# Attention sums over a chunk's slots: from TensorE's identity matmuls to a reduction on VectorE

### Which function is being tuned?

```
for i in range(4):
    q = (h @ Wq.T + bq)[dst]; k = (h @ Wk.T + bk)[src]; v = (h @ Wv.T + bv)[src]
    alpha = sum(q * k, axis=-1) / 4                    # per edge and head
    ex = exp(alpha - segment_max(alpha, dst)[dst])
    a = ex / (segment_sum(ex, dst)[dst] + 1e-16)
    out = segment_sum(a * v, dst)
    x_r = h @ Ws.T + bs
    beta = sigmoid([out, x_r, out - x_r] @ Wbeta.T)
    h = layer_norm(beta * x_r + (1 - beta) * out + h)
    h = gelu(h @ W1.T + b1) @ W2.T + b2 + h
```

### What was edited?

VectorE reduces the nine slots itself, after a drain, straight into a total in SBUF (`running`), or, for a tile's last chunk, into the tile's place in `acc`. The nine identity matmuls of each chunk, ScalarE's copy at the end of each tile, the bank of PSUM and the semaphores between them are removed. The weighing no longer waits for TensorE.

```diff
@@ -194,6 +194,7 @@
         wv = sb("wv", [P, 2, CH + 1, HEADS * VW])
 
         acc = sb("acc", [P, G, HEADS * VW])
+        running = sb("running", [P, HEADS * VW])
         rden = sb("rden", [P, G, HEADS])
         tri = sb("tri", [P, G, 3, HID])
         gate = sb("gate", [P, 4, G])
...
@@ -877,6 +877,7 @@
                 nc.vector.tensor_copy(h_all[:, bass.ds(j * G, G), :], hs[:, :, :])
                 dve.drain()
 
+            nc.vector.memset(running[:, :], 0.0)
             first_inputs(0)
             first_sums(0)
             with dve.Fori(0, T // G - 1) as j:
...
@@ -903,7 +904,7 @@
                 nc.vector.tensor_tensor(delta[:, this, :, :].rearrange("p a h s -> p (a h) s"), score[:, this, :, :].rearrange("p a h s -> p (a h) s"),
                                         score[:, other, :, CH:CH + 1].rearrange("p a h s -> p (a h) s").to_broadcast((P, HEADS, CH + 1)), ALU.subtract).then_inc(S["d_ready"], 1)
 
-            def weigh(g, ql, sums):
+            def weigh(g, ql, total_in):
 
 
                 u, v = g % NB, g % 2
...
@@ -914,11 +915,12 @@
                                         kv[:, bass.ds(u, 1), :, HID:KV].rearrange("p u s (h w) -> p (u s) h w", w=VW),
                                         expo_p.unsqueeze(3).to_broadcast((P, CH, HEADS, VW)),
                                         ALU.mult).then_inc(TR[2], 1)
-                wait_count(dve, S["sum_done"], sums + 2)
                 nc.vector.tensor_tensor(wv[:, bass.ds(v, 1), CH, :].rearrange("p a (h w) -> p (a h) w", w=VW),
-                                        p_acc[:, 0:HEADS * VW].rearrange("p (h w) -> p h w", w=VW),
+                                        running[:, :].rearrange("p (h w) -> p h w", w=VW),
                                         expo[:, bass.ds(v, 1), :, CH:CH + 1].rearrange("p a h s -> p (a h) s").to_broadcast((P, HEADS, VW)),
-                                        ALU.mult).then_inc(S["w_ready"], 1)
+                                        ALU.mult)
+                dve.drain()
+                nc.vector.tensor_reduce(total_in, wv[:, bass.ds(v, 1), :, :].rearrange("p a s w -> p (a w) s"), AX.X, ALU.add)
 
             def slot(j, i, layer, m):
 
...
@@ -933,22 +935,22 @@
                 ql = layer * total + first
                 scores(first, ql, layer)
                 if i:
-                    weigh(first + (2 * NB - 1), ql - 1, ql + layer * T + t - 2)
+                    weigh(first + (2 * NB - 1), ql - 1, acc[:, i - 1, :])
                 else:
                     with dve.If(j > 0):
-                        weigh(first + (2 * NB - 1), ql - 1, ql + layer * T + t - 2)
+                        weigh(first + (2 * NB - 1), ql - 1, acc[:, G - 1, :])
                 if i == 1:
                     with dve.If(j > 0):
                         gate_logits(layer)
                 with dve.Fori(first + 1, base(dve, t + 1)) as g:
                     ql = layer * total + g
                     scores(g, ql, layer)
-                    weigh(g + (2 * NB - 1), ql - 1, ql + layer * T + t - 1)
+                    weigh(g + (2 * NB - 1), ql - 1, running[:, :])
                 with dve.If(j > (LAG - 1 - i) // G):
                     new_state((t - LAG).with_bounds(min_val=0, max_val=T - 1), k, layer * T + t)
                 if i == 0:
                     with dve.If(j > 0):
-                        gated_parts((j - 1).with_bounds(min_val=0, max_val=T // G - 1), m * G)
+                        gated_parts((j - 1).with_bounds(min_val=0, max_val=T // G - 1))
                 if i == 1:
                     with dve.If(j > 0):
                         gated(m)
...
@@ -961,10 +963,10 @@
                 dve.drain().then_inc(S["hs_ready"], 1)
                 nc.vector.tensor_copy(h_all[:, bass.ds(t, 1), :], hs[:, i, :])
 
-            def gated_parts(j, n):
+            def gated_parts(j):
 
                 ts = bass.ds(j * G, G)
-                wait_count(dve, S["acc_saved"], n + 1)
+                dve.drain()
                 accw = acc[:, :, :].rearrange("p i (h w) -> p i h w", w=VW)
                 nc.vector.tensor_scalar(rden[:, :, :], accw[:, :, :, DH], 1e-16, None, ALU.add)
                 nc.vector.tensor_copy(tri[:, :, 1, :], r_all[:, ts, :])
...
@@ -1035,9 +1037,9 @@
                     for i in range(G):
                         slot(j, i, layer, m)
                 ql = (layer + 1) * total
-                weigh(base(dve, T) + (2 * NB - 1), ql - 1, ql + layer * T + T - 2)
+                weigh(base(dve, T) + (2 * NB - 1), ql - 1, acc[:, G - 1, :])
                 m = layer * (T // G) + T // G
-                gated_parts(T // G - 1, m * G)
+                gated_parts(T // G - 1)
                 gate_logits(layer)
                 for k in range(T - LAG, T - G):
                     new_state(k, k % G, layer * T + k + LAG)
...
@@ -1170,12 +1172,6 @@
                                      delta[:, v, :, :].rearrange("p a h s -> p (a h s)"), ACT.Exp)
                 act.drain().then_inc(S["e_done"], 1)
 
-            def save_sum(i, ql, n):
-
-                wait_count(act, S["sum_done"], ql + n + 2)
-                nc.scalar.copy(acc[:, i, :], p_acc[:, 0:HEADS * VW]).then_inc(S["acc_saved"], 1)
-                act.drain().then_inc(S["sum_done"], 1)
-
             def gate_exp(m):
                 wait_count(act, S["z_ready"], m)
                 nc.scalar.activation(gate[:, 1, :], gate[:, 0, :], ACT.Exp, scale=-1.0)
...
@@ -1216,11 +1212,6 @@
                         first = base(act, t)
                         ql = layer * total + first
                         weights_of(first, ql)
-                        if i:
-                            save_sum(i - 1, ql, layer * T + t - 1)
-                        else:
-                            with act.If(j > 0):
-                                save_sum(G - 1, ql, layer * T + t - 1)
                         if i == 1:
                             with act.If(j > 0):
                                 gate_exp(m)
...
@@ -1415,14 +1401,6 @@
                     mm = nc.tensor.matmul(column(i), gT[:, i % 2, c, :], w2[:, bass.ds(layer, 1), c, :], start=False, stop=(c == FC - 1))
                 mm.then_inc(S["f2_done"], 1)
 
-            def add_chunk(g, ql):
-
-                wait_count(pe, S["w_ready"], ql + 1)
-                for s in range(CH + 1):
-                    mm = nc.tensor.matmul(p_acc[:, 0:HEADS * VW], ident[:, :], wv[:, bass.ds(g % 2, 1), s, :],
-                                          start=(s == 0), stop=(s == CH))
-                mm.then_inc(S["sum_done"], 1)
-
             def first_products(j):
                 for i in range(G):
                     if i >= 2:
...
@@ -1453,16 +1430,11 @@
                         with pe.If(j > (LAG - 1 - i) // G):
                             turn(now, h1, 0, "h1_ready", m if now == 0 else None, "h1_turned")
                             inner(now, n, 0)
-                        wait_count(pe, S["acc_saved"], n + 1)
-                        first = base(pe, t)
-                        add_chunk(first, layer * total + first)
                         with pe.If(j > (LAG - 1 - i) // G):
                             outer(now, layer, n)
                         with pe.If(j > (LAG - i) // G):
                             wait_count(pe, S["kv_ready"], n + (T - LAG - 1))
                             project(then, layer + 1, n + (T - LAG - 1), 1)
-                        with pe.Fori(first + 1, base(pe, t + 1)) as g:
-                            add_chunk(g, layer * total + g)
                 m = layer * (T // G) + T // G
                 on, ff = layer * T + T, layer * T + LAG
                 turn((T - LAG - 1) % G, hs, 1, "hs_ready", on + (T - LAG), "hs_turned")
```

More of the change, by code:

```diff
@@ L253, in build @@
         p_f2 = psum[4:6]
-        p_acc = psum[6]
         p_t2 = psum[7]
@@ L263, in build @@
             std_done h1_ready h1_turned h1T_ready f1_done g_done f2_done hs_ready hs_turned hT_ready proj_done
-            x1_ready x1_turned xT_ready hi_done hi_ready fvar_ready fstd_done w_ready sum_done acc_saved raw64_ld
+            x1_ready x1_turned xT_ready hi_done hi_ready fvar_ready fstd_done raw64_ld
             lists_ready lists_st halves_ready halves_turned halvesT_ready hot2_ready hot2_used next_ld src_i_ld
@@ L1240, in _ @@
                                 deviations(m)
-                save_sum(G - 1, (layer + 1) * total, layer * T + T - 1)
                 m = layer * (T // G) + T // G
@@ L1368, in _ @@
             pe.wait_ge(S["ones_ready"], 1)
-            pe.sem_inc(S["acc_saved"], 1)
-            pe.sem_inc(S["sum_done"], 1)
             for name in ("h1_turned", "h1T_ready", "f1_done", "g_done", "f2_done"):
                 pe.sem_inc(S[name], LAG)
-            nc.tensor.matmul(p_acc[:, 0:HEADS * VW], ident[:, :], zeros[:, 0:HEADS * VW], start=True, stop=True).then_inc(S["sum_done"], 1)
             def turn(i, states, bank, name_in, count, name_out, rows=P):
@@ L1439, in _ @@
```

(1 more changed line is left out.)

### What does the profiler show before the change?

The page is one execution under the profiler, slowest core; times in us unless marked ns, Lnnn a source line. Parts: engine busy times, 40 slices in busy tenths (PEclk is TensorE's granted clock), DMA queues, the critical chain, the costliest instruction groups (busy, mean ns, idle before and its releaser), DMA issues.

```text
span 6214.5 us, 87889 instructions
## 1 busy us (share of the span) xinstructions
PE 3244.8 (52%) x16088; PEld 2762.3 (44%) x16089; DVE 3172.3 (51%) x5715; ACT 1212.4 (20%) x2564; POOL 3616.3 (58%) x3778
## 2 busy tenths in 40 slices
PE   5016967744455456444555573445555634455555
PEld 5016967424344444343544452444444433444443
DVE  4523533225566565355566643556666345665563
ACT  0002300111122222111222231112222211122222
POOL 0310011047777776577777756777777477777773
PEclk9999999656666676555666765656667666676676
DMA  1002255134444443344444424444444244444431
GB/s 54 6 8 56 76 185 202 53 70 108 108 109 106 107 107 85 80 108 107 109 106 107 107 74 93 108 107 109 106 107 106 64 104 109 107 107 108 106 104 28
DMA packets 290838, 592.20 MB, mean 95 GB/s; under 512 B 150028, under 2 KB 152490, under 8 KB 282711
## 3 DMA queue, kind: packets, MB, share of 16 engines
q0 software_dynamic: 178608, 493.68, 31.1%
q1 hardware_dynamic: 112062, 97.08, 5.3%
HBM read 552.21 MB, written 39.48 MB: 95 GB/s over the span
## 4 chain that ended last, share of the span: by engine, by line
POOL 36%; issue 26%; PE 14%; DMA 7%; DVE 6%; POOLq 4%; DVEq 3%; SPq 2%; ACT 1%; ACTq 0%
POOL pool_a L514 20%; POOL pool_a L519 15%; PE psum L1316 4%; DMA pool_a<-kvtab,ids 3%; POOLq L299 2%; DMA ids<-slot_ids 2%; PE psum L1386 2%; PE psum L1385 2%; PE psum L1336 2%; PE psum L1275 1%; DVE pool_a L639 1%; POOLq L517 1%; PE psum L1422 1%; SPq L418 1%; DVE score L899 1%
## 5 line engine op out<-in xcount | busy, mean ns | idle before, releaser
L1422 PE MATMUL psum<-wv,ident 128*128 x8352 | 1816.7, 403 | 2190.7 <-DVE wv L918 2178.3
L1422 PEld LDWEIGHTS psum<-wv,ident 128*128 128x128 f32 x8352 | 1706.0, 301 | 2348.3 <-issue 2348.0
L514 POOL DMA_INDIRECT pool_a<-kvtab,ids x1856 | 1789.0, 964 | 627.2 <-issue 595.6
L519 POOL DMA_INDIRECT pool_a<-kvtab,ids x1664 | 1579.6, 949 | 506.9 <-issue 502.3
L893 DVE TENSOR_TENSOR prod<-pool_a,psum 128x1024 f32<-128x1024 f32 x464 | 566.1, 1220 | 1313.2 <-SPq L379 1204.6
L1169 ACT ACT_TABLE_LOAD x384 | 492.7, 1283 | 1965.1 <-DVE delta L903 1868.6
L913 DVE TENSOR_TENSOR wv<-pool_a,psum 128x1088 f32 x464 | 597.2, 1287 | 169.9 <-issue 169.9
L899 DVE TENSOR_REDUCE score<-prod 128x1088 f32 x464 | 597.4, 1287 | 103.9 <-issue 103.9
L532 POOL DMA_INDIRECT xtab<-pool_b,posn x50 | 47.9, 959 | 625.7 <-DVEq L699 619.8
L532 POOL DMA_INDIRECT kvtab<-pool_b,posn x100 | 102.2, 1022 | 467.7 <-ACTq L1137 429.9
L1169 ACT ACTIVATE expo<-delta x464 | 121.9, 263 | 761.9 <-DVE delta L903 757.6
(11 more groups left out here) (206 smaller groups left out, 3302.6 us busy)
## 6 DMA issues: line engine op xcount, KB each, us to landing
pool_a<-kvtab,ids POOLq DMA_INDIRECT x3520
arena<-counts SPq DMA_DIRECT2D x60, 800.0 KB
counts<-pool_b SPq DMA_DIRECT2D x52, 400.0 KB
pool_a<-counts SPq DMA_DIRECT2D x15, 800.0 KB
ids<-slot_ids SPq DMA_DIRECT2D x464, 4.0 KB, 2.3
pool_a<-xtab SPq DMA_DIRECT2D x3, 800.0 KB
slot_ids<-pool_b SPq DMA_DIRECT2D x116, 4.0 KB, 1.4
pool_a<-natural SPq DMA_DIRECT2D x1, 1600.0 KB, 6.3
```

Of the source, the lines that this page charges most:

```text
L514: pool.indirect_dma_start(rows[:, u, s, :], None, table, bass.IndirectOffsetOnAxis(ap=ids[:, u, s:s + 1], axis=0)).then_inc(rows_ld[u], 16)
L519: pool.indirect_dma_start(rows[:, u, s, :], None, table, bass.IndirectOffsetOnAxis(ap=ids[:, u, s:s + 1], axis=0)).then_inc(rows_ld[u], 16)
L1422: mm = nc.tensor.matmul(p_acc[:, 0:HEADS * VW], ident[:, :], wv[:, bass.ds(g % 2, 1), s, :], start=(s == 0), stop=(s == CH))
```

### What were the times without the change?

| | before |
|---|---|
| median of three runs | 6228.71 us (6228.08 to 6236.82) |
| the profiled execution's own time | 6216.4 us |
| its span | 6214.5 us |
| PE busy (TensorE) | 3244.8 us, 52% |
| DVE busy (VectorE) | 3172.3 us, 51% |
| ACT busy (ScalarE) | 1212.4 us, 20% |
| POOL busy (GpSimd) | 3616.3 us, 58% |
| identity matmuls, L1422 | 8352, 1816.7 us busy |
| chain that ended last | POOL 36%, issue 26%, PE 14%, DMA 7%, DVE 6% |

### What happened to the run time?

The kernel now needs 2.6% more time.

| | before | after |
|---|---|---|
| median, same session | 6232.76 us (6228.08 to 6241.34, 4 runs) | 6397.89 us (6395.74 to 6399.79, 4 runs) |
| ratio to before | | 1.0263, 95% interval 1.0245 to 1.0281 |
| span of the profiled execution | 6214.5 us | 6394.1 us |

What follows compares the result with a forecast made beforehand. The prediction took GpSimd's gathers to bound the attention layers, their stretches keeping their length. Saving 6 us at each of four layer ends gave 6228.7 - 24 = 6205 us, range 6175 to 6245 us.

Steps and rivals of the forecast that it cites:

- GpSimd's gathers set the pace in a layer: Attention layers: gathers of 964 ns plus 0.3 us pauses, about 10 us per chunk of eight, set the pace.
- The reduction was put at 1.37 us: VectorE, each chunk: the new reduction takes 1.37 us, judged from reductions of 1287 ns and 2154 ns.
- its way to slower: Reads 136 elements apart cost twice as much, about 3 us more a chunk, about 6280 us; slower had chance 0.16.
- A mean slack of 2.5 us a chunk would take in 1.6 us: VectorE, each chunk: 1.6 us added, pause included, fits the 2.5 us waited for gathers, so gather stretches keep their length.
- Four buffers carry the peaks over: In chunks with four gathers and at tile ends VectorE falls behind, but four buffers carry it over.
- The end of a layer gets 6 us shorter, 24 us in all: Each of four layer ends: without sums queued on TensorE, the state's turn starts sooner, saving 6 us each.
- A few us for TensorE's lower clock: Projections after attention: TensorE may be more often at the lower clock; a few us allowed in the range.

Runs made afterwards that it cites:

- the spacing of the reads: Kernel after the change plus unused reductions of 1,224 elements, read 1 to 136 elements apart, ahead of the first attention layer: 6375.34 us in one run.

### Why was the prediction wrong?

The forecast was 6205 us, faster by 24 us; the kernel became 165 us slower. The main cause of the outcome: the new reduction keeps VectorE 2.33 us longer on each of the 464 chunks, which is more than it had to spare, so buffers come free later and GpSimd, which sets the pace of a layer, stands still. Three measurements show it. With the reduction alone added to the kernel before, the time rose by 190 us (6415.10 against 6224.72 us). With it replaced by a copy of 0.26 us, all else as changed, the time fell to 6208.53 us, 28 us under before. And the four stretches of gathers grew by 206 us while the ends between them shrank by 27 us.

- **GpSimd's gathers set the pace in a layer: right for before, not kept after.** Its instructions kept their 0.95 us and their pause of 0.3 us; what came in were waits for indices, which are loaded once VectorE has freed a buffer: 231.4 us of them in the whole kernel, where there had been 35.8 us.
- **The reduction was put at 1.37 us, read off two others by their element counts: wrong.** It takes 2.33 us. Both of the others read their elements in order; this one reads them 136 apart. With the same elements one or two apart it takes 1.43 us, with four or more apart 2.2 to 2.4 us. A small part is a misreading: the shorter of the two others has 1,088 elements, not 1,152, and read so the pair gives 1.43 us. The forecast had named the spacing as its way to slower and gave slower a chance of 0.16, but priced it at about 6280 us; its own 0.5 us beyond the slack on each of 464 chunks would have been 232 us.
- **A mean slack of 2.5 us a chunk would take in 1.6 us: wrong, and by itself enough to turn the sign.** Of the 2.5 us only 2.2 us were waits for gathers (242.7 us over 110 chunks). And the mean treats the slack as even, which it isn't. By quarters of a layer VectorE had waited 135, 64, 50 and 45 us, and 34 us of the first is for a layer's first chunk. Later quarters have more tiles (8 in the last against 4 in the first) and more gate-and-norm blocks (2 against 0), and some chunks come after only four gathers, 5.0 us, while VectorE needs 8.3. With the reduction cut to five of the nine slots, 1.36 us long, the kernel was still 28 us slower than before.
- **Four buffers carry the peaks over: wrong at this load.** The gate and norm for five tiles stretch three of VectorE's chunks, two to some 15 us and one by a part of 10 us; around one such run GpSimd stood for 7.82, 6.63 and 4.42 us.
- **The end of a layer gets 6 us shorter, 24 us in all: right.** It was 8.7, 6.7, 5.4 and 6.1 us, 27 us in all, since the turn of the finished state no longer queues behind the sums.
- **A few us for TensorE's lower clock: none seen in the gather stretches.** There the granted clock fell from 0.65 to 0.50. With idle matmuls that brought it back to 0.65 the stretches were as long as with it at 0.50, and the time was 6403.92 us. What the lower clock costs at a layer's end is inside the gain of 27 us and was not told apart.

How the miss of 189 us (24 + 165) divides can be read off the three lengths of the one instruction, all else as changed: 28 us under before at 0.26 us, 28 us over at 1.36 us, 165 us over at 2.33 us. The first step, some 52 us from the forecast of -24 us to +28 us, is the error about the slack; the second, 137 us, is the mis-sized instruction. The first 1.1 us of added time cost 55 us, the next 0.97 us cost 137 us: the loss grows faster than the length, as slack runs out in the later quarters. In the four quarters of the second layer GpSimd waited 1.2, 0.6, 7.2 and 17.7 us for indices at 1.36 us, and 1.7, 4.2, 20.6 and 28.9 us at 2.33 us. The division is rough: within a session the runs of the kernel before spread over 13 to 26 us.

Moving a chunk's slots side by side in the buffer doesn't mend it. The reduction then takes 1.43 us, but the multiply that fills the buffer writes nine apart and goes from 1.29 to 2.09 us; the kernel took 6375.05 us (ratio 1.0240, against 1.0263 for the change, intervals overlapping). Whether a sum by adds of whole slots, in order, would be cheap enough was not tried.

### What carries over to other kernels?

Slack on an engine is to be read stretch by stretch, with the buffers' depth in mind: here an engine idle for 2.5 us a step on average waited only 1.5 us a step in the last quarter (44.7 us over 30 chunks), and less than that around the gate and the norm, so added work there held up the engine that sets the pace. Price a strided instruction by a row with the same stride, not by element count alone; and where a layout is turned to please the reader, price the writer too. A gain seen at the ends of stages (here 27 us) can be real and still be small beside a cost that is paid at every step.

### What did the runs show of the hardware?

- VectorE's reduction in float32 steps from 1428 to 2333 ns between a spacing of 8 and of 16 bytes, and stays at 2234 to 2427 ns up to 544 bytes. A multiply of 1,088 elements that writes 36 bytes apart went from 1287 to 2092 ns: the writing side pays a like price.
- In order, the length does not depend on the groups: 5 groups of 384 elements took 2154 ns, 64 groups of 17 1287 ns and 136 groups of nine 1428 ns, which is 1.04 ns for each element more.
- In two profiled executions (the slots side by side, the spacing of the reads) the granted clock of the first 1300 us was 0.75 instead of 0.91 to 0.92. That it cost time there is not shown: the first gather came at 1307.9 and 1308.4 us, and in the others at 1305.3 to 1318.0 us.
